# A decoder layer on one core: masked keys as copies of the null key, and their surplus taken off each softmax total

## Chip, cores and metric

One of the cores of a Trainium2 chip runs the whole kernel. The metric is the device time of one execution in microseconds, as the median of several runs.

## What is computed

The reference is one post-norm decoder layer over 64 sequences of 128 tokens with 128 features. It has three parts, each added to its input and normalised over the features: causal self-attention with one head; cross-attention with 16 heads of 64 features over 120 context rows of 96 features each; and a mixture of 8 experts with the best 2 for each token and a fixed capacity. The change touches the cross-attention. Its core is:

```
q = layer_norm(x, g_norm) @ Wq ; k, v = split(context @ Wkv)
k = concat([null_kv[0], k]) ; v = concat([null_kv[1], v])     # the null key is always visible
sim = einsum(q, k) * scale
sim = where(full_mask, sim, -max)                              # mask of 64 x 120 keys, True for the null key
attn = softmax(sim) ; out = einsum(attn, v) @ Wout ; layer_norm(out, g_out)
```

All entries of the mask are True in the inputs, but the kernel must hold for any mask, and it reads the mask at run time.

## The kernel before

**Tiling and stages.** The 64 sequences go in 16 groups of GB = 4, and a group has four steps k, one for each context (sequence). A step is a software pipeline over three sequences at once: sequence c has its scores made (8 heads at a time, in two halves), sequence c-1 has its probabilities turned and weighed with the values, and sequence c-2 is combined with Wout and normalised. In between, step 0 to 3 carry the self-attention of the next group (self_AV, self_S and the mask in step 1, self_PV in step 2, x1 and its turning in step 3) and the routing of an older group. At the end of step 3 TensorE makes the next group's keys and queries (project, L1258): for each of 8 head pairs three matmuls that use a high and a low part of each operand, 480 columns wide for the keys (4 contexts x 120), 512 for the queries. Keys are kept in kT with room for 121 columns a context; column 120 is the null key, written there once by VectorE (L938). After the loop comes the expert part, which the change does not touch.

**The order of work.** Every engine has its own program, written out by hand in `group(g)`, and semaphores join them. Groups 0, 1 and 15 are unrolled; 2 to 14 are a loop on each engine. `Chain.link` (L80) makes an engine wait for its own instruction, and DVE_LINKS and POOL_LINKS count such waits in one group.

**The mask.** In front of each half's scores `mask_scores` (L1296) writes into both banks of ps_scores, for each row half of the array one matmul: `sel` picks the row of the group's context out of `mask_b` (0 for a visible key, a large negative number for a hidden one), and it is broadcast over 4 heads and 121 columns. The 16 score matmul records (L1304) then accumulate on top:

```
mm(ps_s[:, b, 0:HB * KEYS]..., sel[E * b:E * (b + 1), k, :], mask_b[E * b:E * (b + 1), :]..., start=True, stop=False)
last = mm(ps_s[:, b, KEYS * i:KEYS * (i + 1)], qT[...], kT[...], start=False, stop=(i == HB - 1))
```

GpSimd makes `sel` in step 3 (L467), when the group's scores are done, ahead of `self_scale`.

**A half on its way.** VectorE takes the maximum of each head (top, L957) and subtracts it (shifted, L960). ScalarE exponentiates (P, L700). VectorE sums (total, L967) and takes the reciprocal (rec, L969). GpSimd multiplies P by it (L528). One step later TensorE turns P (L1216), ScalarE copies PT, TensorE weighs the values (L1318), ScalarE copies OT, and TensorE combines (L1332). The value projection of the next step (L1220 to L1222 into ps_values) waits for the OT copy of the second half. VectorE's order in a step is: sum of the previous second half, first shift, out_scale, in step 1 the self-attention mask (sS, L893), sum of the first half, out_residual (r, L1036, with statistics), second shift, then in step 0 the slots, in step 2 the self-attention's residual (L903), in step 3 the routing. TensorE's gate logits of step 3 (L1326) wait for that residual.

**The context.** SP loads ctxT for group g+2 once GpSimd has split group g+1 (L352). GpSimd splits it in step 3 (L458, L461), in time for the key projection.

## Time and profile before

| | |
|---|---|
| runs | 1257.78 us median of 3 (1257.41 to 1258.81) |
| profiled execution | 1254.79 us, span 1252.7 us |
| busy: TensorE, its weight loads | 1160.2 us (93%), 981.1 us (78%) |
| busy: VectorE, ScalarE, GpSimd | 915.7 (73%), 732.4 (58%), 727.9 us (58%) |
| mean granted TensorE clock | 0.971 |
| chain that ended last | TensorE 68%, VectorE 12%, issue 8%, GpSimd 5%, ScalarE 3%, transfers 3% |

The time outside the span is 2.1 us. A matmul in fp32 appears as two records. TensorE's weight loads run beside its matmuls and are booked as an engine of their own. The chain of waits is followed back from the last instruction: each piece is what released the next, or what stood ahead of it on its engine, so a piece of a matmul group in it is the time that the group adds, not its length from first start to last end.

### The profile page before, as it was taken

The page shows a single profiled execution, that of the slowest core. Times are in us where ns is not written, and L with a number is a line of the kernel's source. Part 1 is how long each engine was busy: PE and PEld are TensorE (multiplying, and loading weights), DVE is VectorE, ACT ScalarE, POOL GpSimd, SP SyncE. Part 2 cuts the span into 40 slices and gives each one's busy share as a digit, 9 for nine tenths or more (in the row PEclk, how much of TensorE's full clock was granted, in tenths as well). Part 3 has the DMA queues.
Part 4 walks back from the last instruction along what each step waited for, and adds up shares of the span by engine and source line. Part 5 has one row for each costly group of instructions (what it writes and reads, how often), then busy time and mean ns, then how long its engine had stood idle before and what let it go on. Part 6 is the DMA issues. An engine that isn't in the chain of part 4 may idle for free.

```text
span 1252.7 us, 28507 instructions
## 1 busy us (share of the span) xinstructions
PE 1160.2 (93%) x9890; PEld 981.1 (78%) x9890; DVE 915.7 (73%) x2026; ACT 732.4 (58%) x1262; POOL 727.9 (58%) x819
## 2 busy tenths in 40 slices
PE   6999999999999999999999999999998899999910
PEld 5778888888888888888888888888885588888810
DVE  3777787868687777878787868777786377776747
ACT  4666766676666666676767666666654233333317
POOL 4333464647464655556464747465565367777755
PEclk8999999999999999999999999999998999999965
DMA  6660210101010100101010101010001223332348
GB/s 227 240 182 21 80 40 13 41 17 35 13 35 17 31 25 23 35 13 38 14 40 17 35 13 35 17 31 17 9 23 32 69 80 103 96 93 80 95 133 287
DMA packets 62186, 76.61 MB, mean 61 GB/s; under 512 B 8538, under 2 KB 44387, under 8 KB 62144
## 3 DMA queue, kind: packets, MB, share of 16 engines
q1 hardware_dynamic: 52928, 59.06, 15.4%
q0 software_dynamic: 9216, 17.01, 4.1%
q8 instruction: 25, 0.41, 0.1%
q14 instruction: 17, 0.14, 0.0%
HBM read 35.73 MB, written 42.39 MB: 62 GB/s over the span
## 4 chain that ended last, share of the span: by engine, by line
PE 68%; DVE 12%; issue 8%; POOL 5%; ACT 3%; DMA 3%; POOLq 0%; SPq 0%; DVEq 0%; ACTq 0%
PE ps_work L1332 8%; PE ps_turned L1216 8%; PE ps_values L1318 8%; PE ps_scores L1304 7%; POOL result_rows L624 4%; PE ps_values L1220 4%; PE ps_work L1220 3%; PE ps_values L1221 3%; PE ps_values L1222 3%; PE ps_work L1222 3%; PE ps_work L1221 3%; PE ps_scores L1562 2%; PE ps_turned L1220 2%; PE ps_scores L1299 2%; PE ps_turned L1221 2%
## 5 line engine op out<-in xcount | busy, mean ns | idle before, releaser
L528 POOL TENSOR_TENSOR P<-P,rec 128x968 f32<-128x968 f32 x128 | 233.3, 1823 | 153.4 <-DVE rec L969 150.9
L957 DVE TENSOR_REDUCE top<-ps_scores 128x8 f32<-128x968 f32 x128 | 148.0, 1156 | 94.5 <-PE ps_scores L1304 92.8
L624 POOL DMA_INDIRECT result_rows<-kT,qT x160 | 157.0, 981 | 70.5 <-issue 47.4
L700 ACT ACTIVATE P<-shifted,rn 128x968 f32<-128x968 f32 x128 | 140.6, 1098 | 73.8 <-DVE shifted L960 73.8
L534 POOL DMA_INDIRECT routed_rows<-routed,slot x120 | 122.7, 1022 | 89.3 <-DVE slot L1012 55.8
L967 DVE TENSOR_REDUCE total<-P 128x8 f32<-128x968 f32 x128 | 148.1, 1157 | 29.1 <-ACT P L700 25.5
L960 DVE TENSOR_TENSOR shifted<-ps_scores,top 128x968 f32<-128x968 f32 x128 | 149.3, 1166 | 5.5
L1318 PE MATMUL ps_values<-PT,V 121*64 121x128 f32 x2048 | 144.0, 280 | 5.6 <-ACT PT L652 5.4
L1216 PE MATMUL ps_turned<-ident,P 128*121 128x128 f32 x1024 | 143.8, 283 | 1.4 <-POOL P L528 1.4
L652 ACT ACTIVATE PT<-ps_turned 121x1024 f32<-121x1024 f32 x128 | 130.4, 1019 | 17.7 <-PE ps_turned L1216 15.9
L1216 PEld LDWEIGHTS ps_turned<-ident,P 128*121 128x121 f32 x1024 | 121.6, 183 | 21.9 <-issue 18.5
L1304 PEld LDWEIGHTS ps_scores<-kT,qT 64*128 64x128 f32 x2048 | 135.5, 188 | 2.1
L1304 PE MATMUL ps_scores<-kT,qT 64*128 64x121 f32 x2048 | 134.2, 270 | 0.0
L1318 PEld LDWEIGHTS ps_values<-PT,V 121*64 121x64 f32 x2048 | 109.3, 137 | 29.4 <-issue 10.0
L1332 PEld LDWEIGHTS ps_work<-wout_sb,OT 128*128 128x128 f32 x1024 | 125.7, 194 | 6.8 <-ACT OT L652 1.1
L1332 PE MATMUL ps_work<-wout_sb,OT 128*128 128x128 f32 x1024 | 126.6, 277 | 0.7 <-ACT OT L652 0.7
L652 ACT ACTIVATE V<-ps_values 120x1024 f32<-120x1024 f32 x64 | 65.5, 1024 | 79.2 <-PE ps_values L1222 79.2
L498 POOL TENSOR_SCALAR lne_o<-sq_o 128x1 f32<-128x1 f32 x64 | 12.1, 189 | 153.8 <-ACT squares L718 152.3
L842 ACT ACTIVATE qT<-ps_values 128x1024 f32<-128x1024 f32 x40 | 41.1, 1028 | 98.3 <-PE ps_values L1222 98.3
L652 ACT ACTIVATE OT<-ps_values 128x512 f32<-128x512 f32 x128 | 75.3, 588 | 32.8 <-PE ps_values L1318 32.7
L1562 PE MATMUL ps_scores<-w_e,kT 128*128 128x128 f32 x640 | 77.9, 275 | 0.9 <-DVE kT L1157 0.9
L1562 PEld LDWEIGHTS ps_scores<-w_e,kT 128*128 128x128 f32 x640 | 74.6, 192 | 1.2 <-DVE kT L1157 1.1
(237 smaller groups left out, 2381.9 us busy)
## 6 DMA issues: line engine op xcount, KB each, us to landing
routed_rows<-unused SPq DMA_DIRECT2D x20, 524.0 KB, 6.8
qT<-routed_rows SPq DMA_DIRECT2D x40, 262.0 KB, 2.7
qT<-result_rows SPq DMA_DIRECT2D x16, 512.0 KB, 4.7
xT<-in_xT_dram SPq DMA_DIRECT2D x16, 256.0 KB, 2.6
x_raw<-in_x_dram SPq DMA_DIRECT2D x16, 256.0 KB, 2.8
result_rows<-zeros SPq DMA_DIRECT2D x8, 512.0 KB, 6.5
result_rows<-x SPq DMA_DIRECT2D x16, 256.0 KB, 2.3
out_dram<-P SPq DMA_DIRECT2D x16, 256.0 KB, 3.9
```

Of the source, the lines that this page charges most:

```text
L528: pool.tensor_tensor(part, part, rec[half][:].unsqueeze(2).broadcast_to([T, HH, KEYS]), ALU.mult).then_inc(s["probs_normed"], 1)
L624: pool.indirect_dma_start(out=ys_d, out_offset=bass.IndirectOffsetOnAxis(ap=xg[u % RING][:, r, D:D + 1].bitcast(I32), axis=0), in_=yg[u % ...
L652: return nc.scalar.activation(dst, src, ACT.Copy, **kw)
L700: nc.scalar.activation(P[k % 2][:, HH * half:HH * (half + 1), :].rearrange("p h j -> p (h j)"), shifted[half][:].rearrange("p b h j -> p ( ...
L957: chain.link(v.tensor_reduce(top[:], scores, AX_X, ALU.max))
L960: v.tensor_tensor(shifted[half][:], scores, top[:].unsqueeze(3).broadcast_to([T, 2, HB, KEYS]), ALU.subtract).then_inc(s["shifted_done"], 1)
L967: chain.link(v.tensor_reduce(total[half][:], part, AX_X, ALU.add))
L1216: return nc.tensor.transpose(dst, src, ident[:rows, :rows])
L1304: last = mm(ps_s[:, b, KEYS * i:KEYS * (i + 1)], qT[E * b:E * (b + 1), HB * half + i, k, :], kT[E * b:E * (b + 1), HB * half + i, k, :], s ...
L1318: last = mm(ps_v[E * (i % 2):E * (i % 2 + 1), half, T * (i // 2):T * (i // 2 + 1)], V[par][:, HH * half + i, :], PT[:, HB * (i % 2) + i // ...
L1332: last = mm(ps_w[:, W, 0:D], OT[:, j, :], wout_sb[:, j, :], start=(j == 0), stop=(j == 7))
L1562: last = mm(ps_s[:, u % 2, D * r:D * (r + 1)], hid[u % 2][:, j, 128 * r:128 * (r + 1)], w2_e[e][:, j, :], start=(j == 0), stop=(j == 1))
```

## The change

It removes the mask from the scores. A hidden key is made equal to the null key, before the keys are projected, and what these copies put too much into the softmax's total is subtracted again.

- The context gets a 97th feature row and a 121st column for each sequence. The weights of the keys get a 97th row that holds the null key in each head. In column 120 the context is zero and the 97th row is 1, so the projection itself makes the null key. For a hidden key GpSimd multiplies the 96 features by 0, and the 97th row is 1; for a visible one by 1, and it is 0.
- The key projection is 484 columns wide, and ScalarE's copy of it is flat. The values are projected from the 96 features alone, so a hidden key's value is zero.
- Each total gets `P[null] * (-hidden keys of this sequence)` added, by one small scalar_tensor_tensor on VectorE between the sum and the reciprocal. The counts for all sequences are made once, by a matmul with a diagonal of the counts; once in a group VectorE copies the group's four columns.
- The null key's kT column is no longer written by VectorE, and the matmuls of mask_scores, GpSimd's select with its wait for the scores, and their constants go. Score matmuls start anew instead of accumulating.
- GpSimd's product `mask_ctx` for the next group stands in step 0 behind the first normalisation and ahead of the scatter. It waits for three loads of the group: the context (now in pieces of 480 bytes, into rows of 121 columns), the valid mask spread over 96 partitions, and the hidden mask into row 97. The last two come from DRAM, where SP writes the masks once at the start; SP waits for that before it loads group 1.
- For group 0 a mask is loaded spread over 97 partitions as bytes, ahead of the context, and VectorE expands it.

```diff
@@ SP, at the start @@
-            sp.dma_start(ctxT[:].rearrange("p b j -> p (b j)"), ctxT_in[0]).then_inc(s["ctx_in"], 16)
-            sp.dma_start(wk_f[:], wkv[:, 0:H * E]).then_inc(s["wk_in"], 16)
+            sp.dma_start(mask_first[:], mask[0:GB].rearrange("(o b) j -> o (b j)", o=1).broadcast_to([C + 1, GB * S2])).then_inc(s["first_mask_in"], 16)
+            sp.wait_ge(s["null_col_set"], 1)
+            sp.dma_start(ctxT[:C, :, 0:S2], ctxT_in[0].rearrange("p (b j) -> p b j", b=GB)).then_inc(s["ctx_in"], 16)
+            sp.dma_start(wk_f[:C], wkv[:, 0:H * E]).then_inc(s["wk_in"], 16)
+            sp.dma_start(wk_f[C:C + 1].rearrange("o (h e) -> o h e", h=H),
+                         null_kv[0:1, :].unsqueeze(1).broadcast_to([1, H, E])).then_inc(s["wk_in"], 16)
...
-            for half in range(2):
-                sp.dma_start(mask_u8[B * half:B * (half + 1), :], mask).then_inc(s["mask_in"], 16)
-                sp.dma_start(null_k[E * half:E * (half + 1), :], null_kv[0].rearrange("(e o) -> e o", o=1)).then_inc(s["mask_in"], 16)
+            sp.dma_start(mask_u8[:], mask).then_inc(s["mask_in"], 16)
+            def load_masks(g):
+                rows = slice(g * GB, (g + 1) * GB) if isinstance(g, int) else bass.ds(g * GB, GB)
+                sp.dma_start(valid[:]..., valid_d[rows]....broadcast_to([C, GB * S2])).then_inc(s["ctx_in"], 16)
+                sp.dma_start(ctxT[C:C + 1, :, 0:S2], hidden_d[rows]...).then_inc(s["ctx_in"], 16)
...
+            sp.wait_ge(s["mask_set"], 1)
+            sp.dma_start(valid_d, mask_f[:]).then_inc(s["masks_out"], 16)
+            sp.dma_start(hidden_d, hide_f[:]).then_inc(s["masks_out"], 16)
+            sp.wait_ge(s["masks_out"], 16 * 2)
             load_ctx(1)
@@ GpSimd @@
+            def mask_ctx(g):
+                if isinstance(g, int) and g == 0:
+                    pool.wait_ge(s["first_mask_set"], 2)
+                pool.wait_ge(s["ctx_in"], g * 48 + 16)
+                alone(pool)
+                pool.tensor_tensor(ctxT[:C, :, 0:S2], ctxT[:C, :, 0:S2], valid[:], ALU.mult).then_inc(s["ctx_masked"], 1)
...
                     if k == 3 and more(g):
-                        pool.wait_ge(s["scores_done"], 2 * GB * (g + 1))
-                        select(g + 1)
                         self_scale(g + 1)
+                    if k == 0 and more(g):
+                        mask_ctx(g + 1)
                     if k == 0 and places(g):
                         pool.wait_ge(s["slots_done"], g - 1)
@@ ScalarE @@
-                        copy(kT[:, i, :, 0:S2], bank(i)[:, 0:GB * S2].rearrange("p (b j) -> p b j", b=GB)).then_inc(s["a_kept"], 1)
+                        copy(kT[:, i].rearrange("p b j -> p (b j)"), bank(i)[:, 0:GB * KEYS]).then_inc(s["a_kept"], 1)
@@ VectorE @@
+            def count_hidden(g):
+                of = minus_hidden[:, g * GB:(g + 1) * GB] if isinstance(g, int) else minus_hidden[:, bass.ds(g * GB, GB)]
+                chain.link(v.tensor_scalar(group_hidden[:], of, 1.0, None, ALU.mult))
+
-            def sum_probs(m, par, half):
+            def sum_probs(m, par, half, b):
                 dve.wait_ge(s["probs_done"], m)
                 part = P[par][:, HH * half:HH * (half + 1), :]
                 chain.link(v.tensor_reduce(total[half][:], part, AX_X, ALU.add))
+                chain.link(v.scalar_tensor_tensor(total[half][:], part[:, :, S2], group_hidden[:, b:b + 1], total[half][:],
+                                                  ALU.mult, ALU.add))
                 wait(dve, s["probs_normed"], m - 2)
                 v.reciprocal(rec[half][:], total[half][:]).then_inc(s["totals_done"], 1)
...
                     if p:
-                        sum_probs(cnt, (k + 1) % 2, 1)
+                        sum_probs(cnt, (k + 1) % 2, 1, (k - 1) % GB)
+                    if k == 0 and c:
+                        count_hidden(g)
@@ TensorE @@
-                        mm3(bank(i)[:, 0:GB * S2], (wk_hi[:, at], wk_lo[:, at]),
+                        mm3(bank(i)[:, 0:GB * KEYS], (wk_hi[:, at], wk_lo[:, at]),
...
-            def mask_scores(k):
-                for b in range(2):
-                    mm(ps_s[:, b, 0:HB * KEYS].rearrange("p (i j) -> p i j", i=HB), sel[E * b:E * (b + 1), k, :],
-                       mask_b[E * b:E * (b + 1), :].unsqueeze(1).broadcast_to([E, HB, KEYS]), start=True, stop=False)
...
-                              kT[E * b:E * (b + 1), HB * half + i, k, :], start=False, stop=(i == HB - 1))
+                              kT[E * b:E * (b + 1), HB * half + i, k, :], start=True, stop=True)
...
-                            pe.wait_ge(s["sel_set"], g + 1)
                         wait(pe, s["shifted_done"], cnt)
-                        mask_scores(k)
```

## Rows read from the trace of the kernel before

**Rows 1.** Busy time by stretch, a steady group; us and instructions (x), granted clock, DMA.
```profile
core 0: us, PE busy (x) PEld busy (x) DVE busy (x) ACT busy (x) POOL busy (x), PEclk, DMA share, GB/s
496.00:554.00 58.00, 57.65 (x533) 49.17 (x532) 44.93 (x97) 39.15 (x68) 33.68 (x37) 1.00 0.09 26
```

**Rows 2.** Instructions of lines 1299 and 1304: shortest, median, longest in ns.
```profile
L1299 PEld LDWEIGHTS ps_scores<-mask_b,sel x256: 92/93/93, 32.2 to 939.2; 64*128 64x128 bf16 x128
L1299 PE MATMUL ps_scores<-mask_b,sel x256: 363/377/378, 32.2 to 939.2; 64*128 64x484 bf16 x128
...
L1304 PEld LDWEIGHTS ps_scores<-kT,qT x2048: 182/188/198, 32.2 to 940.1; 64*128 64x128 f32 x187
```

**Rows 3.** Chain of waits, steps 3 and 0: start us, us, what.
```profile
492.94 0.87 PE ps_turned L1216 x8
493.81 0.38 PE ps_scores L1299 x2
...
498.79 1.02 PE ps_values L1318 x16
499.81 1.06 PE ps_turned L1216 x8
500.88 0.31 PE ps_scores L1299 x2
501.19 0.88 PE ps_scores L1304 x16
```

**Rows 4.** Chain of waits, from step 1 into step 2 of the same group.
```profile
511.60 0.70 DVE sS L893
...
512.93 1.16 DVE total L967
514.09 0.02 issue
514.11 0.04 DVE rec L969
...
518.56 0.58 ACT OT L652
...
519.19 0.49 PE ps_values L1220
519.68 0.23 PE ps_values L1221
```

**Rows 5.** Waits from 200 to 900 us: total us, times, longest us.
```profile
PEld ps_values L1220 <- ACT OT L652: 3.5, 12, 0.3
```

**Rows 6.** VectorE in order of time: start, us, line, operation, idle before.
```profile
486.30 0.19 DVE L980 TENSOR_TENSOR eq<-eq,rev 128x32 f32<-128x32 f32 x1
...
526.85 1.17 DVE L957 TENSOR_REDUCE top<-ps_scores 128x8 f32<-128x968 f32 x1 [0.79 <-PE ps_scores L1304]
...
529.33 1.13 DVE L903 SCALAR_TENSOR_TENSOR r<-ps_work,s_rec,x_raw 128x128 f32<-128x128 f32 x4
...
540.08 0.82 DVE L1036 SCALAR_TENSOR_TENSOR r<-scaled,rs_o,x_late 128x128 f32<-128x128 f32 x1
```

**Rows 7.** GpSimd in order of time, step 0 and step 3.
```profile
506.88 1.08 POOL L534 DMA_INDIRECT routed_rows<-routed,slot  x1 [4.18 <-DVE slot L1012]
...
538.95 1.80 POOL L528 TENSOR_TENSOR P<-P,rec 128x968 f32<-128x968 f32 x1 [0.92 <-DVE rec L969]
```

**Rows 8.** TensorE in order of time, step 3: the gate logits.
```profile
530.60 1.05 PE L1326 MATMUL ps_work<-wgT,x2T 128*128 128x8 f32 x8
```

**Rows 9.** Groups by line from 200 to 900 us, GpSimd: busy us, mean ns, idle before.
```profile
L461 POOL TENSOR_TENSOR ctxT_lo<-ctxT,ctxT_hi 96x480 fp32r<-96x480 f32 x12 | 14.7, 1224 | 2.2 <-POOL ctxT_hi L458 2.2
...
L467 POOL COPY sel<-ident_b 128x512 bf16 x12 | 7.5, 626 | 0.0
```

**Rows 10.** Transfers by issue: count, KB each, median us to landing.
```profile
ctxT<-in_ctxT_dram SPq DMA_DIRECT2D x16, 180.0 KB, 2.4
```

**Rows 11.** Chain of waits at the start.
```profile
2.66 0.43 SPq L311
...
3.14 6.00 DMA wk_f<-in_cross_Wkv_dram
```

**Rows 12.** Chain of waits in the last group.
```profile
935.56 1.17 DVE total L967
```

More of the change, by code:

```diff
@@ L132, in decoder @@
         wq_hi, wq_lo = sb("wq_hi", [D, H * E], F32R), sb("wq_lo", [D, H * E], F32R)
-        wk_hi, wk_lo = sb("wk_hi", [C, H * E], F32R), sb("wk_lo", [C, H * E], F32R)
+        wk_hi, wk_lo = sb("wk_hi", [C + 1, H * E], F32R), sb("wk_lo", [C + 1, H * E], F32R)
         wv_hi, wv_lo = sb("wv_hi", [C, H * E], F32R), sb("wv_lo", [C, H * E], F32R)
@@ L158, in decoder @@
         x1T_hi, x1T_lo = sb("x1T_hi", [D, GB, T], F32R), sb("x1T_lo", [D, GB, T], F32R)
-        ctxT = sb("ctxT", [C, GB, S2])
-        ctxT_hi, ctxT_lo = sb("ctxT_hi", [C, GB, S2], F32R), sb("ctxT_lo", [C, GB, S2], F32R)
+        ctxT = sb("ctxT", [C + 1, GB, KEYS])
+        ctxT_hi, ctxT_lo = sb("ctxT_hi", [C + 1, GB, KEYS], F32R), sb("ctxT_lo", [C + 1, GB, KEYS], F32R)
         qT = sb("qT", [128, HP, GB, T])
@@ L448, in _ @@
             chain = Chain(pool, s["pool_chain"])
+            chain.link(pool.memset(ctxT[:C, :, S2:KEYS], 0.0))
+            pool.memset(ctxT[C:C + 1, :, S2:KEYS], 1.0).then_inc(s["null_col_set"], 1)
+            pool.wait_ge(s["null_col_set"], 1)
             chain.link(pool.memset(ident[:], 0.0))
@@ L471, in _ @@
                                fill=MASKED, base=0, channel_multiplier=1).then_inc(s["causal_set"], 1)
-            chain.link(pool.memset(neg_half[:], -0.5))
-            chain.link(pool.memset(mask_b[:], 0.0))
-            chain.link(pool.memset(ident_b[:], 0.0))
-            for half in range(2):
-                chain.link(pool.affine_select(out=ident_b[:], in_=ident_b[:], pattern=[[-1, B]], compare_op=ALU.not_equal,
-                                              fill=1.0, base=-B * half, channel_multiplier=1))
             chain.link(pool.memset(zeros[:], 0.0))
             pool.memset(unused[:], 0.0).then_inc(s["zero_set"], 1)
+            mask_ctx(0)
             split_ctx(0)
-            select(0)
             for t in (before, ones_b):
@@ L492, in _ @@
             chain.link(pool.tensor_scalar(limit[:], rev[:], -float(CAP), float((X + 1) * CAP), ALU.mult, ALU.add))
+            chain.link(pool.memset(neg_half[:], -0.5))
             pool.memset(top[:], 0.0).then_inc(s["consts"], 1)
@@ L934, in _ @@
             v.tensor_tensor(wq_lo[:], wq_f[:], wq_hi[:].bitcast(F32), ALU.subtract).then_inc(s["wq_split"], 1)
-            dve.wait_ge(s["mask_in"], 16 * 4)
+            dve.wait_ge(s["mask_in"], 16)
             chain.link(v.tensor_copy(mask_f[:], mask_u8[:]))
-            v.tensor_scalar(mask_b[:, 0:S2], mask_f[:], 1.0, -MASKED, ALU.subtract, ALU.mult).then_inc(s["mask_set"], 1)
-            v.tensor_copy(kT[:, :, :, S2:KEYS], null_k[:].unsqueeze(1).unsqueeze(1).broadcast_to([128, HP, GB, 1])).then_inc(s["null_set"], 1)
+            v.tensor_scalar(hide_f[:], mask_f[:], -1.0, 1.0, ALU.mult, ALU.add).then_inc(s["mask_set"], 1)
+            dve.wait_ge(s["ident_set"], 1)
+            chain.link(v.tensor_reduce(valid_count[:], mask_f[:], AX_X, ALU.add))
+            v.tensor_scalar(count_diag[:], ident[:B, :B], valid_count[:, 0:1], None, ALU.mult).then_inc(s["count_set"], 1)
             self_residual(0)
@@ L947, in _ @@
                 for j in range(2):
-                    last = v.tensor_scalar(routed[:, j, b, D:D + 1].bitcast(I32), ps_s[:, 0, 0:1], float(K2 * B),
+                    v.tensor_scalar(routed[:, j, b, D:D + 1].bitcast(I32), ps_s[:, 0, 0:1], float(K2 * B),
                                            float(K2 * (b - GB) + j), ALU.mult, ALU.add)
-            last.then_inc(s["rows_set"], 1)
+            v.tensor_scalar(minus_hidden[:], ps_s[:, 0, B:2 * B], -float(S2), None, ALU.add).then_inc(s["rows_set"], 1)
             dve.wait_ge(s["rows_set"], 1)
@@ L1288, in _ @@
             pe.wait_ge(s["consts"], 1)
+            pe.wait_ge(s["count_set"], 1)
+            mm(ps_s[:, 0, B:2 * B], ones_b[:B, :], count_diag[:], start=True, stop=True)
             mm(ps_s[:, 0, 0:1], before[:], ones_b[:, 0:1], start=True, stop=True).then_inc(s["token_no"], 1)
@@ L1394, in group @@
                         for j in range(2):
-                            last = mm3(ps_v[:S2, j, :], (ctxT_hi[:, k, :], ctxT_lo[:, k, :]),
+                            last = mm3(ps_v[:S2, j, :], (ctxT_hi[:C, k, 0:S2], ctxT_lo[:C, k, 0:S2]),
                                        (wv_hi[:, BANK * j:BANK * (j + 1)], wv_lo[:, BANK * j:BANK * (j + 1)]))
@@ L1588 @@
 POOL_LINKS = 9
-DVE_LINKS = 43
+DVE_LINKS = 52
 def kernel(**inputs):
```

43 lines of the change are left out of this document (22 added, 21 removed).

## The prediction

> **What bounds the kernel now.** I read the busy shares by stretch first, and there one steady group of the attention loop, fourteen of which (groups 1 to 14) look alike and take 58 us each: TensorE is busy for 57.65 of 58.00 us, VectorE for 44.93, GpSimd for 33.68, and the granted clock is 1.00, the 2.4 GHz level [rows 1]. So an instruction taken off TensorE should be worth what it takes, unless another engine's result is due in the same place. The chain of waits tells where that is. In the stretch from 492.94 us it runs on TensorE for 18 us [rows 3], then leaves it once in a group: after the self-attention scores of step 1 it goes through VectorE and ScalarE and comes back with the value projection of step 2, from 511.60 to 519.19 us [rows 4]. The view of the waits says that this is the rule: the value projection waits for OT's copy once in each of the 12 groups from 200 to 900 us, 0.3 us at most [rows 5]. TensorE's own work and the other engines' are therefore nearly level in that stretch, and there a saving on TensorE buys nothing.
>
> **Mask matmuls, removed.** 256 records of 484 columns, two for each half of each context, two side by side in the row halves of the array [rows 2]. In the chain a pair adds 0.31 us (0.38 in a group's first step), and the 16 score matmuls behind it 0.88 us [rows 3]. The full 0.31 is the upper bound of a saving. I don't take it, since a pair also covers something. Sixteen value-weighting matmuls after a full-array one take 1.02 us where sixteen score matmuls behind the mask take 0.88, though both are 64-wide tiles at the same pace; eight transposes take 1.06 us after half-array tiles and 0.87 after full-array ones [rows 3]. A switch of tile shape thus costs 0.14 to 0.19 us, paid today inside the mask's 0.31. Without the mask the scores pay it: 0.88 + 0.17 = 1.05 against 1.19 us, a saving of 0.14. The lower bound adds the first weight load that nothing hides, 188 ns against the mask's 93 [rows 2]: 0.31 - 0.19 - 0.09 = 0.03. I take 0.14 (nearest rows: the same switch, same type), and 0.20 in the first step.
>
> Of the eight halves of a group, two lie in the stretch bound by VectorE (step 1's second, step 2's first): nothing saved, covered by the chain of [rows 4]. Five count in full, one by half: in step 3 the gate logits must wait for the residual r, which VectorE ends at 529.33 + 1.13 = 530.46 us [rows 6], and they start at 530.60 [rows 8]. That leaves 0.14 us, so I count 0.07. Saved: 0.20 + 4 x 0.14 + 0.07 = 0.83 us.
>
> **VectorE, added.** One small scalar_tensor_tensor on each half's total (8 values a partition), linked, between the sum and the reciprocal. A small linked operation takes 0.19 us (486.30) [rows 6], and the hop to the next 0.02 (total ends at 514.09, rec starts at 514.11) [rows 4]: 0.21. From below, it can hardly be under half of that; from above, one scalar_tensor_tensor of the trace took 0.82 [rows 6]. I take 0.22, by the nearest row. Eight in a group are 1.8 us on an engine with 13 us free. Exactly one lies on the chain, between total at 512.93 and rec at 514.11 [rows 4]: step 2's projection is 0.22 late. Behind it queue r, its statistics, the next maximum and shift; ScalarE's exponential and OT's copy wait for them, then TensorE. Next in line is the maximum at 526.85, which had 0.79 us of idle time before it [rows 6]: three additions (0.66) less TensorE's own delay fit. The count of hidden keys (once a group, 128x4) falls where VectorE waits for scores in step 0; if that cover went it would cost 0.2.
>
> **Wider key projections.** 24 matmuls with 484 instead of 480 columns. A 512-column one takes 0.23 us in the chain [rows 4], so 24 x 4/512 x 0.23 = 0.04 us. ScalarE's copies grow by the same 1%, behind the projections.
>
> **GpSimd.** The selection (626 ns) and its wait for the scores leave step 3; a product of the size of ctxT_lo (1224 ns) comes in step 0 [rows 9]. There GpSimd stands between the normalisation and the scatter, idle for 4.18 us until the slots are ready [rows 7], and the product fits. It adds a wait for three loads, behind which the scatter is queued, and behind that the next normalisation. The loads are issued after the split in step 3, some 20 us earlier, and a context lands in 2.4 us [rows 10]; bounds: nothing to 1.2 us. SP issues two more transfers a group in a queue that mostly waits. If that cover went, the normalisation of step 1 would be late first. I take 0.
>
> **Start and ends.** One more transfer stands ahead of the context and of wk; an issue takes 0.43 us, and the chain goes through wk's 6.00 us transfer [rows 11]. Behind it VectorE must also expand the first mask, GpSimd multiply. In exchange three small transfers and GpSimd's selection constants go. SP now holds the loads of group 1 until the masks are written back; they are needed only behind the first scores. 0.43 to 1.5, I take 0.9. In the first and last group the chain passes through VectorE often; in the last, total at 935.56 is on it [rows 12] with two more like it. Three additions there (0.66) against four or five masks (0.6): 0, within 1 us. The expert part is untouched.
>
> **The sum.** A group: -0.83 + 0.22 + 0.04 = -0.57; fourteen: -8.0; with the start +0.9: -7.1 us. The profiled execution took 1254.79 us around a span of 1252.7; it becomes 1247.7. The median of the runs, 1257.78, stands 3.0 above it, so I forecast 1250.7. A measurement of this kernel can tell about 0.2%, 2.5 us, from no change.
>
> **Rivals.** *Full price (0.17).* The switch is no cost of its own, and the scores start where the mask did: 0.38 + 4 x 0.31 + 0.14 - 0.26 = 1.50 us a group, 21 in all, with the start -20: 1237.7. For it: the chain books 0.31 to the mask. Against it: the 0.14 to 0.19 that every change of tile shape shows [rows 3]. The Trainium skill (TensorEngine Tiling (Array Packing), Key Properties) says that changing the tiling mode drains the engine; by that rule the border has its price with or without the mask, and this rival could not happen.
>
> *Nothing left (0.13).* The saving is the lower bound, 0.03 (0.07 in the first step, 0 in step 3): 0.19 - 0.26, a loss of 0.07 a group, with the start 1259.7; if the border costs only a little less, 1257. For it: the fp32 weight load is twice as long [rows 2]. Against it: the 1.02 us already contain an exposed fp32 load.
>
> *Slower: the correction blocks (0.13).* One scalar_tensor_tensor with both inputs in SBUF took 0.82 us at 540.08 [rows 6], ending just after GpSimd's normalisation, which ran from 538.95 for 1.80 [rows 7]. If the new one costs x, the stretch loses x, and the maximum at 526.85 is late by 3x - (x - 0.14) - 0.79 = 2x - 0.65. A group changes by -0.83 + 0.04 + x + 2x - 0.65: slower from x = 0.48. With x = 0.82 it is +1.0 a group, 1273. For it: the operand pattern steps over 121 columns, and both inputs are SBUF. Against it: each normalisation waits for the reciprocal behind this very operation, so GpSimd has mostly nothing running then. The Trainium skill (SBUF — State Buffer, Who interferes with whom) states that a VectorE instruction with two SBUF inputs contends with a GpSimd instruction that reads SBUF, and the loser waits in full; the 0.82 us row agrees.
>
> *The masking comes late (0.02).* GpSimd's product waits for loads and pushes scatter and normalisation: over 1260. That the change does not do what it says is hardly possible for the matmuls, which are gone from the program.
>
> **Numbers.** The forecast has 0.55. Its own range is 1245 to 1255 (saving 0.10 to 0.20, start 0.4 to 1.5). The range 1237 to 1259 takes in the full price and nearly all of "nothing left", and leaves out the blocked correction. Faster by over 0.2%: 0.55 + 0.17 = 0.72; within: 0.14; slower: 0.14.
>
> **What would show it.** Right: in the chain the 16 score matmuls take 1.02 to 1.08 us after the transposes; the steady group lasts 57.4 us; VectorE's correction takes about 0.2 us and starts right behind the sum; the value projection of step 2 waits for OT 0.4 us or more, and 7.8 us lie between it and the self-attention mask. Wrong: scores at 0.88 (full price), a correction of 0.5 us or more, a maximum in step 2 without idle time before it, GpSimd waiting for loads in step 0, or wk_hi more than 1.5 us later.

## The result, and the profile after

The changed kernel takes 1255.41 us (median of 20 runs, 1254.14 to 1257.15) where the kernel before took 1257.35 beside it (median of 20, 1255.01 to 1260.94). The ratio is 0.9986, interval 0.998 to 0.9993: 1.8 us off, inside the 0.2% that I took as hardly to be told from no change, though the interval leaves out 1. 7.1 us were forecast. The execution profiled after has a span of 1253.4 us, 0.7 longer than before; a second profile of the kernel before tells why it isn't shorter.

The stretch of [rows 1], after (columns as there):

```profile
496.00:554.00 58.00, 57.14 (x518) 48.61 (x517) 47.62 (x106) 39.25 (x68) 34.10 (x37) 1.00 0.10 29
```

TensorE has 15 instructions fewer and is busy for 0.5 us less, VectorE 2.7 us more. Where that lies on the path is seen in the chain of waits, which follows [rows 3] and [rows 4] step by step (start us, us, what):

```profile
492.73 0.87 PE ps_turned L1248 x8
493.60 1.09 PE ps_scores L1332 x16
...
510.98 0.70 DVE sS L914
...
512.31 1.16 DVE total L995
513.50 0.24 DVE total L996
...
518.19 0.59 ACT OT L669
518.82 0.49 PE ps_values L1252
```

The score matmuls now follow the transposes directly and take 1.09 us; with the mask it was 0.31 + 0.88 = 1.19. So 0.10 of the 0.31 was saved at a border (a border is a place where the tile shape changes from one matmul to the next). The correction (L996) stands between the sum and the reciprocal and takes 0.24 us; from sS to the value projection it is 7.84 us, where [rows 4] have 519.19 - 511.60 = 7.59.

The wait of [rows 5], after (total us, times, longest us), has grown from 3.5 us in 12 to 7.8 in 12, about 0.65 each:

```profile
PEld ps_values L1252 <- ACT OT L669: 7.8, 12, 0.6
```

The correction as one group of instructions, over the whole trace (shortest, median and longest in ns), and VectorE in order of time at the places of [rows 6]:

```profile
L996 DVE SCALAR_TENSOR_TENSOR total<-P,group_hidden,total x128: 225/227/230, 40.9 to 944.7; 128x8 f32<-128x8 f32 x128
```

```profile
526.37 1.17 DVE L980 TENSOR_REDUCE top<-ps_scores 128x8 f32<-128x968 f32 x1 [0.41 <-PE ps_scores L1332]
...
539.45 1.51 DVE L1066 SCALAR_TENSOR_TENSOR r<-scaled,rs_o,x_late 128x128 f32<-128x128 f32 x1
```

None of 128 corrections took over 230 ns, so nothing held them up, and step 2's maximum still has 0.41 us of idle time before it. GpSimd at the places of [rows 7]:

```profile
502.52 1.12 POOL L479 TENSOR_TENSOR ctxT<-ctxT,valid 96x480 f32<-96x480 f32 x1
...
506.37 1.08 POOL L551 DMA_INDIRECT routed_rows<-routed,slot  x1 [2.73 <-DVE slot L1042]
...
539.01 1.80 POOL L545 TENSOR_TENSOR P<-P,rec 128x968 f32<-128x968 f32 x1 [1.19 <-DVE rec L999]
```

The product fits: the scatter still waits for the slots, 2.73 us instead of 4.18. The chain at the start, against [rows 11]:

```profile
2.66 5.16 DMA mask_first<-in_mask_dram
7.84 0.41 DVE valid L898
...
8.89 0.20 DVE wqk L905
9.14 2.08 PE ps_work L1259 x2
...
33.57 1.17 PE ps_scores L1332 x16
```

The chain no longer goes through wk but through the first mask's transfer and VectorE's expansion of it, behind which wqk and the first self-attention matmul stand. The first scores start at 33.57, before at 32.43.

**The books of the change.** The same matmul, the first of the self-attention, in two groups of the loop far apart, from TensorE in order of time, after and then before:

```profile
211.86 1.13 PE L1259 MATMUL ps_work<-xT,wqk 128*128 128x512 f32 x2
...
848.96 1.13 PE L1259 MATMUL ps_work<-xT,wqk 128*128 128x512 f32 x2
```

```profile
211.41 1.12 PE L1227 MATMUL ps_work<-xT,wqk 128*128 128x512 f32 x2
...
850.74 1.12 PE L1227 MATMUL ps_work<-xT,wqk 128*128 128x512 f32 x2
```

Eleven groups lie between the two starts: 637.10 / 11 = 57.92 us a group after, 639.33 / 11 = 58.12 before. That is -0.20, or -2.9 over fourteen, where -8.0 was forecast. The start adds 1.1, the last group and what follows it, up to the first product of the expert part (VectorE's multiplication kT<-qT,ps_work), 0.3. Together -1.5, and indeed that product comes 1.46 us earlier (987.95 against 989.41). The runs say -1.8.

### The profile page after: what moved, and what is told of

The parts are those of the page before. It is cut to its first block, busy times and chain, and to the rows that moved or that the text cites. A ratio compares the mean times of both kernels' runs of the same rounds, so it can differ in the third digit from the quotient of the medians.

```text
span 1253.4 us, 28302 instructions
## 1 busy us (share of the span) xinstructions
PE 1146.4 (91%) x9635; PEld 966.0 (77%) x9635; DVE 955.1 (76%) x2174; ACT 734.0 (59%) x1262; POOL 735.2 (59%) x817
## 4 chain that ended last, share of the span: by engine, by line
PE 67%; DVE 14%; issue 9%; POOL 4%; DMA 3%; ACT 2%; POOLq 0%; SPq 0%; DVEq 0%; ACTq 0%
PE ps_work L1360 8%; PE ps_turned L1248 8%; PE ps_scores L1332 8%; PE ps_values L1346 7%; POOL result_rows L641 4%; PE ps_values L1252 3%; PE ps_work L1252 3%; PE ps_values L1254 3%; PE ps_values L1253 3%; PE ps_work L1254 3%; PE ps_work L1253 3%; PE ps_turned L1252 2%; DVE top L980 2%; PE ps_turned L1254 2%; PE ps_turned L1253 2%
## 5 line engine op out<-in xcount | busy, mean ns | idle before, releaser
L1332 PE MATMUL ps_scores<-kT,qT 64*128 64x121 f32 x2048 | 148.0, 284 | 1.7 <-DVE shifted L983 0.9
L1332 PEld LDWEIGHTS ps_scores<-kT,qT 64*128 64x128 f32 x2048 | 124.3, 187 | 18.5 <-DVE shifted L983 1.7
```

The costliest lines, as they stand in the source:

```text
L1332: last = mm(ps_s[:, b, KEYS * i:KEYS * (i + 1)], qT[E * b:E * (b + 1), HB * half + i, k, :], kT[E * b:E * (b + 1), HB * half + i, k, :], s ...
```

## The experiments

All ratios are against the kernel before on the same chip, with a 95% interval. The periods of a group come from the same two rows as above.

**Without the mask alone.** The kernel before without its mask matmuls and without TensorE's wait for the selection; no correction, nothing else changed.

```diff
-                        mask_scores(k)
...
-                              kT[E * b:E * (b + 1), HB * half + i, k, :], start=False, stop=(i == HB - 1))
+                              kT[E * b:E * (b + 1), HB * half + i, k, :], start=True, stop=True)
```

> The kernel before without the mask matmuls and without TensorE's wait for the selection (the masking is left out; the selection, the keys and the totals stay). Theory: a removed pair saves only what the scores do not take over, 0.11 us in five halves and 0.18 in the first step's first, nothing in the two halves of the stretch that VectorE bounds and little in step 3's first; about 0.55 us a group, 57.55 to 57.65 us instead of 58.12, and 8 us in all: 0.993 to 0.994. Scores take 1.09 us in the chain. Rival (full price, lost elsewhere in the change): scores stay at 0.88 in a kernel that has nothing else of the change, 1.3 us or more a group, 0.985.

Measured: 1246.88 us, ratio 0.9932 (0.9919 to 0.9946). Chain of waits, behind the transposes, and the marks on TensorE:

```profile
496.52 1.09 PE ps_scores L1304 x16
```

```profile
210.25 1.12 PE L1227 MATMUL ps_work<-xT,wqk 128*128 128x512 f32 x2
...
842.25 1.13 PE L1227 MATMUL ps_work<-xT,wqk 128*128 128x512 f32 x2
```

The group is 57.45 us, 0.66 less than before, and the scores take 1.09 here too. So the border's price is not the mask's: the 0.21 over 0.88 is paid by whichever matmul comes first. How it comes about is seen in the weight loads in order of time, in the change (transposes, then scores) and in the kernel before (mask, then scores):

```profile
492.34 1.07 PEld L1248 LDWEIGHTS ps_turned<-ident,P 128*121 128x121 f32 x8
493.53 0.64 PEld L1332 LDWEIGHTS ps_scores<-kT,qT 64*128 64x128 f32 x10
```

```profile
500.81 0.10 PEld L1299 LDWEIGHTS ps_scores<-mask_b,sel 64*128 64x128 bf16 x2
500.81 1.07 PEld L1304 LDWEIGHTS ps_scores<-kT,qT 64*128 64x128 f32 x16
```

Behind the mask, which has their own tile shape, the first load of the scores starts with the mask's matmul. Behind the transposes it starts 0.20 us after the last transpose does (493.33), and 0.20 us also stand ahead of the mask's load in the kernel before. So a border costs what this late load of 0.19 us costs, whatever comes behind it. The Trainium skill (TensorEngine Tiling (Array Packing), Key Properties) says that a switch of mode needs a drain; these rows agree.

One half saves nothing that the prediction counted: step 3's first. From step 2's value projection to the gate logits, with two halves of scores between them, it is 11.42 us before and 11.31 without the mask, which is the 0.11 of one border.

**The correction alone.** The kernel before with the extra VectorE instruction, against zeros.

```diff
                 chain.link(v.tensor_reduce(total[half][:], part, AX_X, ALU.add))
+                chain.link(v.scalar_tensor_tensor(total[half][:], part[:, :, S2], no_hidden[:, 0:1], total[half][:],
+                                                  ALU.mult, ALU.add))
```

> The kernel before with only the small correction added to each total (against a count of zero). Theory: it costs 0.26 us a group, once, in the stretch from the self-attention scores to step 2's value projection, which goes from 7.6 to 7.85 us; a little more where step 3's gate logits wait for the residual (up to 0.1); with the last group 4 to 6 us: 1.003 to 1.005. Rival (VectorE hides it): 1.000. Rival (it blocks against GpSimd): 0.5 us or more for one, over 1.010.

Measured: 1264.43 us, ratio 1.0064 (1.0049 to 1.0078). An undisturbed group takes 58.38 us, 0.26 more, all of it between the self-attention scores and step 2's value projection (8.93 us against 8.68). The chain again has 0.24 us for it and 7.83 us from sS to the projection:

```profile
516.97 0.70 DVE sS L896
...
519.48 0.24 DVE total L971
...
524.80 0.49 PE ps_values L1225
```

The total is 8.0 us longer, but 14 x 0.26 is 3.6, and the last group with its tail gives 1.6 more (from the last self-attention mark to the first product of the expert part 140.24 us, before 138.67). One group of the profile took 62.81 us. There VectorE's residual r of step 2 runs beside GpSimd's normalisation; VectorE and GpSimd in order of time, then TensorE's busy time and the granted clock by stretch (columns as in [rows 1]):

```profile
118.11 1.87 DVE L1041 SCALAR_TENSOR_TENSOR r<-scaled,rs_o,x 128x128 f32<-128x128 f32 x1 [0.26 <-issue]
```

```profile
118.03 1.80 POOL L531 TENSOR_TENSOR P<-P,rec 128x968 f32<-128x968 f32 x1 [0.37 <-DVE rec L974]
```

```profile
122.00:124.00 2.00, 0.92 (x16) 0.90 (x18) 1.97 (x6) 0.94 (x1) 0.00 (x0) 1.00 0.00 0
...
128.00:130.00 2.00, 2.00 (x11) 1.90 (x10) 1.34 (x2) 1.48 (x2) 1.74 (x4) 0.50 0.00 0
```

r takes 1.87 us instead of 0.31, everything behind it on VectorE is late, TensorE is busy for only 0.92 of 2.00 us, and then its granted clock is 0.50, the 1.2 GHz level, until nearly 132 us. I call this a lost collision: two engines start within 0.1 us of each other, and one is held up until the other is done. That it makes the missing 2.8 us is a theory, and it is tested below.

**The change without the correction.**

```diff
-                chain.link(v.scalar_tensor_tensor(total[half][:], part[:, :, S2], group_hidden[:, b:b + 1], total[half][:],
-                                                  ALU.mult, ALU.add))
```

> The changed kernel without the correction of the totals (that part is left out; the counts are still copied). Theory: the group falls by 0.26 us and by some 0.1 in step 3, from 57.92 to 57.55 to 57.65 us, the whole by 4 to 6 us against the changed kernel, to 0.994 to 0.996 of the kernel before. Rival (the correction is off the chain and something else ate the gain): 57.9 us, no different from the changed kernel.

Measured: 1250.67 us, ratio 0.9956 (0.9942 to 0.9969). Ten of its groups take 57.65 us, 0.26 less than the change; two take 60.32 and 58.74, and in both r took 2.00 us beside GpSimd. The stretch is back at 7.58:

```profile
512.53 0.70 DVE sS L914
...
520.11 0.49 PE ps_values L1250
```

But 57.65 is 0.20 more than the 57.45 without the mask alone. By stretches 0.14 of it lies in one place, the query projections, which the change doesn't touch: from the first to the last of them 5.37 us, in the kernel before and in the one without the mask 5.23. The same matmul in the groups by source line, before and after (ns as above):

```profile
L1221 PE MATMUL ps_work<-x1T_hi,wq_lo x50: 389/389/390, 201.0 to 899.2; 128*128 128x512 f32 x50
```

```profile
L1253 PE MATMUL ps_work<-x1T_hi,wq_lo x51: 392/395/401, 199.7 to 897.5; 128*128 128x512 f32 x51
```

The same shape and types at the same clock, 6 ns slower each. What differs is where the tensors lie in SBUF. Two kernels test that.

**Aligned starts.** Four fillers of 32 bytes, so that the turned tokens and the context begin at multiples of 64 bytes.

```diff
+        sb("fill_a", [128, 8])
...
-        ctxT_hi, ctxT_lo = sb("ctxT_hi", [C + 1, GB, KEYS], F32R), sb("ctxT_lo", [C + 1, GB, KEYS], F32R)
+        sb("fill_b", [128, 8])
+        ctxT_hi = sb("ctxT_hi", [C + 1, GB, KEYS], F32R)
+        sb("fill_c", [128, 8])
+        ctxT_lo = sb("ctxT_lo", [C + 1, GB, KEYS], F32R)
+        sb("fill_d", [128, 8])
```

> The changed kernel with four fillers of 32 bytes a partition, so that the normalised tokens and the context parts start at multiples of 64 bytes, as they do in the kernel before. Theory (addresses): the query projections go back from 0.234 to 0.228 us each in the chain, 24 of them a group, 0.14 us, a period of 57.78 instead of 57.92 us, 2 us in all. Rival (the denser stream, or the other engines' traffic at that moment): 0.234 stays, and the period with it.

Measured: 1255.2 us, ratio 0.9997 (0.9988 to 1.0006), a group of 57.90 us. The query projections stay where they were, so alignment of the tokens isn't it:

```profile
L1258 PE MATMUL ps_work<-x1T_hi,wq_lo x51: 394/394/395, 200.0 to 897.6; 128*128 128x512 f32 x51
```

**The same places.** The change with its new tensors moved behind all others and fillers in their place, so that every tensor ahead of the context lies where it lay before.

```diff
-        valid = sb("valid", [C, GB, S2])
-        minus_hidden, group_hidden = sb("minus_hidden", [128, B]), sb("group_hidden", [128, GB])
+        sb("fill_1", [128, 360])
...
+        sb("fill_2", [128, 152])
...
+        valid = sb("valid", [C, GB, S2])
+        minus_hidden, group_hidden = sb("minus_hidden", [128, B]), sb("group_hidden", [128, GB])
```

> The changed kernel with its new tensors moved behind the others and fillers in the gaps, so that every tensor that comes ahead of the context (the query weights and the tokens among them) has the address of the kernel before. Theory (addresses, of the weights too): the query projections go back from 0.2335 to 0.2276 us apart, the stretch between the first and the last from 5.37 to 5.23 us, a group from 57.91 to 57.77, 2 us in all. Rival (something that runs beside them, or the array's own state after denser work): 5.37 stays.

Measured: 1253.68 us, ratio 0.9985 (0.9976 to 0.9994). The runs can't tell that from the change's 0.9986; the trace can:

```profile
L1256 PE MATMUL ps_work<-x1T_hi,wq_lo x50: 388/389/390, 201.6 to 896.0; 128*128 128x512 f32 x50
```

389 ns again, from first to last 5.23 us, and the group takes 57.81. So the addresses are the cause: 0.14 us in the query projections, of which the whole group got back 0.1. Which tensor's (the weights', or the tokens' against the weights') isn't separated.

**The first mask later.** VectorE expands the first mask behind the scaling of wqk instead of ahead of it.

```diff
-            dve.wait_ge(s["first_mask_in"], 16)
-            v.tensor_copy(valid[:]..., mask_first[:C]).then_inc(s["first_mask_set"], 1)
...
             v.tensor_scalar(wqk[:], ps_s[:, 1, 0:D], float(D) ** -0.5, None, ALU.mult).then_inc(s["setup_done"], 1)
+            dve.wait_ge(s["first_mask_in"], 16)
+            v.tensor_copy(valid[:]..., mask_first[:C]).then_inc(s["first_mask_set"], 1)
```

> The changed kernel with VectorE expanding the first mask after it has scaled the self-attention weights, instead of before. Theory: the start is late because that scaling waits for the 5.2 us of the mask's transfer; it goes from 8.9 to about 6 us, and the first scores from 33.6 to 32.6 us or less; 1 us in all, within what the runs resolve, so the trace decides. Rival (the transfer of wk and the later context set the start): first scores stay at 33.4 to 33.6.

Measured: 1255.29 us, ratio 0.9989 (0.998 to 0.9998). The first scores start at 34.29, no earlier. The chain has only moved, to GpSimd's product and split of the first context:

```profile
2.66 4.89 DMA mask_first<-in_mask_dram
...
8.63 1.12 POOL ctxT L479
...
34.29 1.17 PE ps_scores L1332 x16
```

**The first mask later, and loaded first.** The same, with SP issuing that transfer ahead of all others.

```diff
@@ SP, at the start @@
+            sp.dma_start(mask_first[:], mask[0:GB]....broadcast_to([C + 1, GB * S2])).then_inc(s["first_mask_in"], 16)
...
-            sp.dma_start(mask_first[:], mask[0:GB]....broadcast_to([C + 1, GB * S2])).then_inc(s["first_mask_in"], 16)
```

> The changed kernel with the first mask's transfer issued ahead of all others, and VectorE expanding it after the scaling of the self-attention weights. Theory: the last order alone moved the start's chain to GpSimd's product and split, which also wait for that transfer; 1.9 us earlier, it frees both, and the first scores come at 32.6 to 33.0 us instead of 33.6 (changed kernel) and 34.3 (late expansion alone); about 1 us in all. Rival (wk's transfer, which is one issue later, holds as much): 33.5 us.

Measured: 1254.42 us, ratio 0.9983 (0.9974 to 0.9992); the first scores start at 32.36, 1.2 us before those of the change and level with the kernel before. The start's cost is thus the order of transfer, expansion and product, and in the trace it is taken back; the totals, 0.9983 and 0.9986, are too close to tell.

**The correction twice.**

```diff
                 chain.link(v.scalar_tensor_tensor(total[half][:], part[:, :, S2], group_hidden[:, b:b + 1], total[half][:],
                                                   ALU.mult, ALU.add))
+                chain.link(v.scalar_tensor_tensor(total[half][:], part[:, :, S2], group_hidden[:, b:b + 1], total[half][:],
+                                                  ALU.mult, ALU.add))
```

> The changed kernel with the correction of each total done twice (the count is zero for these inputs, with others the second would be one too many). Theory: each lies on the chain once in a group at 0.26 us, and the second delays step 2's maximum past its idle time, so the gate logits and all behind move too: 0.26 plus 0.1 to 0.4 us a group, 58.3 to 58.6 us, 6 to 10 us in all. Rival (a fixed cost of having the operation at all, a second one free): 57.9.

Measured: 1266.09 us, ratio 1.0082 (1.0068 to 1.0096). A group takes 58.52 us, 0.60 more than with one. Besides the same stretch (+0.26), the way to the gate logits grew by 0.23 and the one to the turning of x1 by 0.12: the next maximum's 0.41 us of cover is used up by a second one, as three of them are 0.7. The first correction hides in two of these three places, the second in none.

**Step 1's residual later.** The residual and its statistics behind the second shift, to take the whole piece of VectorE's queue off the chain of [rows 4].

```diff
-                    if q and not last_step:
+                    late = last_step or (k == 1)
+                    if q and not late:
...
-                    if q and last_step:
+                    if q and late:
```

> The changed kernel with the output residual and its statistics of step 1 put behind the second shift on VectorE. Theory: they lie on the chain that bounds that stretch (from rec at 513.8 to the maximum at 514.8, 1.0 us), so the value projection of step 2 comes as early as TensorE's own work, or the copy of PT, allows: from 8.93 to about 8.4 us between self-attention scores and value projection, a group at 57.3 to 57.5 us, 6 to 8 us in all, 0.992 to 0.994 of the kernel before. Rival (the copy of PT and OT bound the stretch at the old place anyway): under 0.2 us a group.

Measured: 1264.6 us, ratio 1.0075 (1.0062 to 1.0089). The stretch did shrink, from 8.93 to 8.39 us, but the next one, to the gate logits, grew from 3.88 to 5.03. GpSimd in order of time, then the chain of waits:

```profile
521.48 0.19 POOL L515 TENSOR_SCALAR lne<-mv 128x4 f32<-128x4 f32 x1 [1.71 <-DVE mv L1071]
...
525.31 1.84 POOL L545 TENSOR_TENSOR P<-P,rec 128x968 f32<-128x968 f32 x1
```

```profile
525.37 1.31 DVE x L1084
...
533.31 1.14 DVE r L924 x4
```

With the statistics late GpSimd's rs is late, and its normalisation behind it: 10.50 us after sS (514.81) instead of 9.18 in the change. VectorE's x (L1084) comes a little earlier than in the change, 10.56 us after sS instead of 11.17, and so 0.06 us behind that normalisation. It is held up, 2.64 us instead of 1.11 (the row stands in the last section), and the self-attention's residual (L924) and the gate logits follow late. Group 1 has no scatter yet, and there GpSimd is in time: its normalisation, x, and TensorE's marks at both ends of the group:

```profile
114.83 1.80 POOL L545 TENSOR_TENSOR P<-P,rec 128x968 f32<-128x968 f32 x1 [0.61 <-DVE rec L999]
```

```profile
116.80 1.10 DVE L1084 TENSOR_SCALAR x<-r,mv,rs 128x128 f32<-128x128 f32 x4
```

```profile
96.78 1.13 PE L1260 MATMUL ps_work<-xT,wqk 128*128 128x512 f32 x2
...
154.19 1.12 PE L1260 MATMUL ps_work<-xT,wqk 128*128 128x512 f32 x2
```

This group takes 57.41 us, inside the 57.3 to 57.5 that I expected, where the same group of the change takes 57.92; groups 2 to 13 of this kernel take 58.5. So there was room behind the shift, 0.5 us of it in this one group, and a new lost collision used up more than that. Whether the groups of the loop would gain as much without it is not tested.

**Both repairs together.** Early and late-expanded first mask, and the same places.

> The same start, and the addresses of the kernel before. Theory: the two add, first scores at 32.6 to 33.0 us and a group of 57.80, together 2.5 us under the changed kernel, near 0.9965 of the kernel before. Rival (what the start gains is waited away in the first two groups): only the 1.5 us of the addresses.

Measured: 1252.49 us, ratio 0.997 (0.9959 to 0.9981), 3.8 us below the kernel before and 2.8 below the change on the same chip (1255.31, next): the best version here that keeps the whole computation. The first scores start at 31.91, a group takes 57.81. The start's chain goes through wk's transfer again, from 4.59 us for 4.62.

**Change and kernel before once more**, both unaltered.

> The changed kernel as it is, on the chip of the two above. Groups of 57.91 us, first scores at 33.6 +- 0.5; the ratio 0.998 to 0.9995. The expert part, which the change leaves alone and which took 2.1 us more in its first profile than before, comes out at either length (theory: it varies between executions with the transfers it waits for); rival: again 2 us longer, so a cost of the change.

> The kernel before, unaltered, for a second profile of it. Scatter theory: the expert part, 202.26 us from its first to its last product in the first profile, is up to 3 us longer here, with more than 9.5 us of waits for loaded rows; groups 2 to 13 at 58.12 us again, unless step 2's residual loses to GpSimd's normalisation in one of them (r 1.9 to 2.0 us instead of 0.35), which adds 1.1 us to that group, and over 3 more where the granted clock falls behind it. Rival, the expert part is longer in the changed kernel by the change itself: 202.3 here within 0.5.

Measured: 1255.31 us, ratio 0.9988 (0.9979 to 0.9996), and 1256.25 us, ratio 0.9996 (0.9985 to 1.0007). The groups repeat within 0.02 us: 57.90 and 58.12. The start doesn't: first scores at 34.36 (first profile 33.57), and at 32.41 (32.43). So the change's start costs 1.1 to 1.9 us by these two pairs; in the other four kernels that keep the old start the first scores come between 31.63 and 33.29, so it scatters by about as much. The expert part, the same code in all, took 205.49 us from its first to its last product in the one (first profile 204.69) and 203.72 in the other (202.26). It grows with its waits for loaded rows (by the view of waits 9.5 and 11.5 us in the two profiles of the kernel before, 12.4 and 14.6 in the two of the change). The first profile of the kernel before was the shortest of all in this part. Six profiles without the changed keys lie between 202.26 and 206.98, mean 204.1, eleven with them between 202.96 and 205.49, mean 204.1 too: scatter, no cost of the change. It hid the gain in the profiled spans.

**r and the normalisation kept apart.** In three kernels GpSimd's normalisation of step 2 waits until r is made: the kernel before, the change without its correction, and the kernel before with the correction.

```diff
                     if c:
+                        if k == 2:
+                            pool.wait_ge(s["r2_done"], GB * g + 1)
                         norm_probs(cnt + 1, k % 2, 0)
```

> The kernel before; in step 2 GpSimd's normalisation of the first half waits until VectorE's residual r is made, so that the two, which start 0.05 us apart in the kernel before, no longer run at once. Tie theory: r is never over 0.4 us in step 2 of a group of the loop, no group is over 58.3, the ratio is 0.998 to 0.9995 with less scatter among the runs. Rival, the tie is hardly ever lost in the kernel before: ratio 1.0, and up to 1.001 since the normalisation ends 0.15 us later.

> The changed kernel without the correction (that part of the softmax's total is left out), with the same wait. In its first profile two groups took 60.32 and 58.74 us instead of 57.65, and in both r took 2.00 us beside a normalisation that had started 0.05 behind it. Tie theory: every group from 2 to 13 takes 57.6 to 57.8, the granted clock does not fall between 60 and 940 us, and the ratio is 0.0005 to 0.002 below the 0.9956 of the kernel without the wait. Rival, the long groups have another cause: they come again with r at 0.35.

> The kernel before with the correction against zeros and the same wait. Without the wait it took 8.0 us more than the kernel before, where fourteen groups (3.6) and the last group with its tail (1.6) explain 5.2; the profile had one group of 62.81 us, in which r took 1.87 and the granted clock then fell to 0.50 for about 6 us. Tie theory: that group is gone and the ratio falls from 1.0064 to 1.003 to 1.0045. Rival, the wait changes nothing: 1.0064 within its interval.

Measured, with the value without the wait in brackets: 1256.35 us, 1.0 (1); 1249.4 us, 0.9944 (0.9956); 1261.03 us, 1.0041 (1.0064). The intervals of the last two pairs overlap (0.9929 to 0.996 with 0.9942 to 0.9969; 1.0027 to 1.0055 with 1.0049 to 1.0078), so the totals alone make it only likely; the traces make it plain. In the first little was to be gained: both profiles of the kernel before have no lost collision in groups 1 to 14, and one in group 0 (r at 60.34 takes 1.88 us), which the wait removes without a change in the total. In the other two the long groups are gone, all from 57.61 to 57.65 and from 58.36 to 58.37 us, and so is the lower clock between 60 and 940 us. VectorE, then GpSimd, in the change without the correction, first where the collision was lost, then with the wait:

```profile
233.93 2.00 DVE L1064 SCALAR_TENSOR_TENSOR r<-scaled,rs_o,x 128x128 f32<-128x128 f32 x1
```

```profile
233.98 1.80 POOL L545 TENSOR_TENSOR P<-P,rec 128x968 f32<-128x968 f32 x1
```

```profile
464.34 0.35 DVE L1066 SCALAR_TENSOR_TENSOR r<-scaled,rs_o,x 128x128 f32<-128x128 f32 x1
```

```profile
464.94 1.80 POOL L545 TENSOR_TENSOR P<-P,rec 128x968 f32<-128x968 f32 x1 [0.64 <-DVE r L1066]
```

So the books of the correction alone close: 3.6 + 1.6, and 2.9 for the lost collision (1.0064 - 1.0041 of 1256), 8.1 against 8.0 measured. And the correction's price in the change, taken against the version without collisions, is 0.9986 - 0.9944 = 0.0042, or 5.3 us: 3.6 in the groups, the rest in the last group and its tail (137.90 us without it, 138.99 with it), give or take the scatter.

## Why the prediction was right in direction and wrong in size

Forecast were -7.1 us, measured -1.8: inside the range, just outside the likeliest case's own, and a gain clear of 0.2% did not come. That the wide range held the result is no merit of the sum. Two terms of it failed. The mask's removal was to save 0.83 us a group and saved 0.66, and the query projections, which had no term at all, took 0.14. The bounds of "nothing left" would have given 1257 to 1259.7, so that rival came nearest in size but not by its mechanism, for the scores did get shorter. Step by step:

- **Which side bounds the kernel: right.** The correction shows once in a group, in the one stretch named, and the mask saves nothing there (8.68 us with and without it). The 57.4 us for a group was read off a window of 58.00 us; from the period of 58.12 it would have been 57.55, and it is 57.92.
- **The border: right in kind, wrong in size.** The switch of shape is paid with or without the mask, so "full price" fell. But the scores take 1.09 us and not 1.05. That leaves 0.10 to 0.11 a border instead of 0.14, and about 0.18 instead of 0.20 in the first step, and the half of step 3 that was counted at 0.07 saved nothing. Small pieces elsewhere gave some 0.04 back. Over a group 0.66 instead of 0.83: of the missing 0.36 us a group this is 0.17.
- **The correction: nearly right.** 0.24 us with its hop, 0.26 a group with and without the rest of the change, instead of 0.22: 0.04 of the missing. It opened no collision in the change: r starts at 467.06 us there, the normalisation at 467.32, where they are 0.05 apart before.
- **Wider keys: right,** some 0.04.
- **The term that was not in the sum:** the query projections, at new addresses, 0.14 a group. The change "doesn't touch" them, and so I gave them no line. With it the books close: -0.66 + 0.26 + 0.04 + 0.14 = -0.22, measured -0.20. (The version with the old addresses got 0.1 of the 0.14 back.)
- **The start: wrong in route and size.** I priced an issue ahead of wk, but wk_hi came only 0.32 us later. What bound was VectorE, which must expand the mask ahead of wqk (8.80 us; before 5.96), and then GpSimd: 1.1 to 1.9 us instead of 0.9. I named that expansion and took it for short; its wait for a 5.16 us transfer was what counted.
- **The last group: 0.3 instead of 0,** within its bound and within scatter: the kernel before with the extra wait took 140.40 us for what took 138.67 and 138.57 without it, and there the granted clock alone, 0.82 instead of 0.88 on average over the 28 us from 948 to 976 us, makes 1.7 us.
- **GpSimd: right.** No wait for the loads, scatter and normalisation on time.
- **The blocked correction: fell,** with 230 ns at most in 128. The conflict that the rival rests on is there, but it meets r. In step 3 of the change r (L1066) takes 1.51 us instead of 0.82: it starts 0.63 us earlier, inside GpSimd's normalisation (539.01 to 540.81), and ends as before, 0.15 behind it. That is off the chain. In step 2 a lost collision takes 2.00 us where r has 0.35. The Trainium skill (SBUF — State Buffer, Who interferes with whom) states that the loser waits in full; these rows agree.

In time: fourteen groups were forecast to give 8.0 us. The mask's removal fell 2.4 short of that, the addresses took back 2.0 and the correction 0.6 (5.0 of the missing 5.1), the start up to 1.0 and the tail 0.3.

## What to carry to other kernels

Where removing an instruction also moves a switch of shape onto the next one, price it by the row with the same pair of neighbours and carry the width of the bounds into the total: fourteen groups made 2.4 us of slips of 0.03 us a border and 0.07 in one half. A change that puts tensors ahead of others also moves the operands of matmuls that it doesn't touch, so compare their durations first, and put new tensors behind the old ones. Where single groups of a loop are longer than the rest, look for two engines that start within 0.1 us of each other on the same memory, and for a lower clock behind the gap; a wait that orders them cost nothing here (ratio 1.0 in the kernel before) and took some 1.5 and 2.9 us off two others, by medians whose intervals overlap. Look for them also when a reordering does not pay: in the kernel with the late residual such a pair hid the 0.5 us that its one undisturbed group gains.

## What the hardware showed that I had not expected

- The same 512-column matmul takes 389 or 395 ns, and follows its neighbour after 0.228 or 0.234 us, with the addresses of the tensors as the only difference. Starts of the tokens at multiples of 64 bytes didn't change that.
- r starts 0.05 to 0.07 us ahead of the normalisation in groups 1 to 14 of the kernel without the correction, and in twelve of these fourteen the normalisation is held up (1.96 us instead of 1.80), in two r is (2.00 instead of 0.35). The first costs nothing, the second 1.1 us of TensorE, and in one of the two, as in the kernel with the correction alone, the granted clock then fell to 0.50 and made 2.7 and 4.4 us of it. In the other no lower clock followed, though TensorE's gap of 0.88 us ahead of the scores was the same in both; what decides is not shown.
- VectorE's x in the kernel with the late residual was held up in the same way in groups 2 to 15, with one tensor from SBUF and two columns of scalars, 2.64 us instead of 1.11, behind a normalisation that started at 525.31:

```profile
525.37 2.64 DVE L1084 TENSOR_SCALAR x<-r,mv,rs 128x128 f32<-128x128 f32 x4
```

- Two small VectorE instructions cost more than twice as much as one (0.87 against 0.26 us a group), since the first uses up cover of the second.
